# Four attentions in one kernel: where queries are projected, who copies them, and where the last output projections stand

## What was changed

In the narrow attentions VectorE copies out all turned tiles of PSUM bank 1 from the second key tile on (in L2 those of the first query tile as well), which ScalarE did before. In L2 the second query tile is projected into the bank of `scores1`, and ScalarE splits it before it copies the first tile; GpSimd zeroes the padded buffers only once the norm is done. In the wide attentions the last unit of L1 and the last two of L3 do the output projection of unit u-1 behind their scores and ahead of the turning; in L3 VectorE subtracts that unit's heads ahead of the masks. L1 takes the next norm's statistics before it is passed, also across the boundary of the two program groups, and the gated network normalises before it splits its first weights.

```diff
@@ Core
+    def take_statistics(self, t):
+        self.begun_ahead = True
+        self.nc.vector.bn_stats(self.stats[:, self.norms % 2, t, :], self.X[:, t, :]).then_inc(self.norm_sems[0], 1)
@@ LayerNorm
-        self.begun = False
+        self.begun, self.core.begun_ahead = self.core.begun_ahead, False
@@ Uses
-    def __init__(self, layer, name, uses):
-        self.tile = layer.bank(name)
+    def __init__(self, layer, name, uses, tile=None):
+        self.tile = layer.bank(name) if tile is None else tile
@@ gated_attention (L1), vector
-            after = core.norm_behind(ln)
             for t in BOTH:
                 add_out(UNITS - 1, t)
                 summed[1 - t].wait_empty(dve, "wo", UNITS - 1)
-                if after:
-                    after.vector_begin(t)
+                core.take_statistics(t)
             dve.sem_inc(core.passed[2], 1)
@@ gated_attention (L1), tensor
                 score(u, 2)
                 score(u, 3)
+                if not more:
+                    project_out(u - 1, 0)
                 turn_probs(u, 0)
                 turn_probs(u, 1)
...
                 linear_scores(u, 1)
+                if not more:
+                    project_out(u - 1, 1)
                 linear_scores(u, 2)
-                if u >= 1:
+                if u >= 1 and more:
                     project_out(u - 1, 0)
...
-                if u >= 1:
+                if u >= 1 and more:
                     project_out(u - 1, 1)
@@ narrow_attention (L0, L2)
-        summed = [Uses(L, "summed0", [("q", t) for t in BOTH] + [("wo",)]),
+        summed = [Uses(L, "summed0", [("q", t) for t in BOTH if rope or t == 0] + [("wo",)]),
                   Uses(L, "summed1", [("kv", t) for t in BOTH] + [("wo",)])]
+        queries_in = [summed[0], summed[0] if rope else Uses(L, "second", [("q", 1)], scores[1])]
...
-            return use[:2] == ("q", 1) and bank_of[use] == 1
+            return bank_of[use] == 1 and (use[1] == 1 or not rope and use[0] == "q")
@@ narrow_attention, gpsimd
+            pool.wait_ge(ln.xn_ready, ln.before + TPS)
             if rope:
-                pool.wait_ge(ln.xn_ready, ln.before + TPS)
                 pool.wait_ge(padded, 32)
             weights.zero(kT, zeroed)
@@ narrow_attention, vector
                 rotate(1, QUERIES, 1, 2)
+                dve.wait_ge(zeroed, SLOTS)
+                for use in uses("k", 1):
+                    if taken_by_vector(use):
+                        take_turned(dve, nc.vector.tensor_copy, use)
                 low_queries(1, 0, 2)
                 low_queries(1, 1, 2)
             else:
                 for t in BOTH:
                     low_keys(t)
                     low_queries(t)
-            dve.wait_ge(zeroed, SLOTS)
+                dve.wait_ge(zeroed, SLOTS)
+                for use in uses("q", 0) + uses("k", 1):
+                    if taken_by_vector(use):
+                        take_turned(dve, nc.vector.tensor_copy, use)
@@ narrow_attention, scalar
-            take_all("q", 0)
-            for part in range(2 if rope else 1):
-                high_queries(1, part, 2 if rope else 1)
+            if rope:
+                take_all("q", 0)
+                for part in range(2):
+                    high_queries(1, part, 2)
+            else:
+                high_queries(1)
+                take_all("q", 0)
             take_all("k", 1)
             take_all("q", 1)
@@ gated_ffn (L1), vector
+            ln.vector(dve)
             split_in(0)
-            ln.vector(dve)
@@ causal_attention (L3), vector
+                if u + AHEAD >= UNITS:
+                    split_heads(u - 1)
                 for h in range(GROUP):
                     mask_scores(u, h)
-                if u >= 1:
+                if 1 <= u < UNITS - AHEAD:
                     split_heads(u - 1)
@@ causal_attention (L3), tensor
                 score(u)
                 if u + AHEAD < UNITS:
                     project_q(u + AHEAD)
+                else:
+                    project_out(u - 1)
                 for pair in range(2):
                     turn_probs(u, pair)
-                if u >= 1:
+                if 1 <= u < UNITS - AHEAD:
                     project_out(u - 1)
```

More of the change, by code:

```diff
@@ L118, in __init__ @@
                           for name in ("stats", "moments", "log_var", "rstd", "xn")]
-        self.norm_tiles, self.norms, self.norm_of = 0, 0, {}
+        self.norm_tiles, self.norms, self.norm_of, self.begun_ahead = 0, 0, {}, False
         self.stats = ctx.enter_context(nc.sbuf_tensor("stats", [P, 2, TPS, 6], F32))
@@ L1546, in sources @@
                 return (x.rearrange("p (h d) -> p h d", d=HD) for x in (rotated[:, t, 0:QN], rotated[:, t, QN:NR]))
-            return (summed[0].tile.rearrange("p (h d) -> p h d", d=HD),
+            return (queries_in[t].tile.rearrange("p (h d) -> p h d", d=HD),
                     summed[1].tile[:, 0:HD].rearrange("p (h d) -> p h d", d=HD))
@@ L1658, in low_queries @@
                                                q_pad[:, t, here, 0:HD], ALU.mult, ALU.subtract)\
-                    .then_inc(split_ready[QUERIES] if rope else summed[0].emptied, 1)
+                    .then_inc(split_ready[QUERIES] if rope else queries_in[t].emptied, 1)
             def mask_scores(h):
@@ L1751, in high_queries @@
                 else:
-                    summed[0].wait_full(act, "q", t)
+                    queries_in[t].wait_full(act, "q", t)
                 for copy in (0, 1):
@@ L1820, in project @@
                 at, n = ((0, QN), (QN, QKV - QN))[k]
-                summed[k].wait_free(pe, ("q", "kv")[k], t)
+                bank = (queries_in[t], summed[1])[k]
+                bank.wait_free(pe, ("q", "kv")[k], t)
                 for c in range(C):
-                    last = nc.tensor.matmul(summed[k].tile[:, 0:n], ln.xT[:, c, t * P:(t + 1) * P],
+                    last = nc.tensor.matmul(bank.tile[:, 0:n], ln.xT[:, c, t * P:(t + 1) * P],
                                             w_qkv[:, c, at:at + n], start=(c == 0), stop=(c == C - 1))
-                last.then_inc(summed[k].filled, 1)
+                last.then_inc(bank.filled, 1)
             def turn_in(use):
@@ L1834, in turn_in @@
                 else:
-                    summed[0].wait_empty(pe, "q", t)
+                    queries_in[t].wait_empty(pe, "q", t)
                 bank.wait_free(pe, *use)
```

## What the kernel has to compute

```python
x = x + L0_attn(layernorm(x))   # 32 heads of 16, 8 kv heads, rotary, causal; biases
x = x + L0_ffn(layernorm(x))    # linear + 8 low-rank experts, routed by the sequence's mean
x = x + L1_attn(layernorm(x))   # 32 heads of 128, 8 kv heads: 0.5 * window softmax + 0.5 * gated linear
x = x + L1_ffn(layernorm(x))    # silu(gate) * up, hidden 1376, low-rank additions
x = x + L2_attn(layernorm(x))   # 32 heads of 16, one kv head, ALiBi, causal
x = x + L2_ffn(layernorm(x))    # linear + 4 experts, top 1
x = x + L3_attn(layernorm(x))   # 32 heads of 128, 8 kv heads, rotary, causal
x = x + L3_ffn(layernorm(x))    # linear + 8 experts, top 2

def attn(x):                    # common core of the attentions
    q, k, v = project(x)
    p = softmax(mask(q @ k.T / sqrt(d)))
    return (p @ v) @ Wo
```

## The kernel as it stood

| what | value |
|---|---|
| time, median of 3 (range) | 652.68 us (651.79 to 652.85) |
| profiled execution: time; span of its slowest core | 657.17 us; 654.7 us |
| spans of the 8 cores | 637.0 to 654.7 us |
| mean granted TensorE clock, per core | 0.925 to 0.973 |
| busy: TensorE, weight loads, VectorE, ScalarE, GpSimd | 588.1, 488.6, 443.6, 385.9, 87.1 us |
| end of L1 attention (last output projection to the next stage's first TensorE work) | 343.90 to 353.10 us |
| L2 attention's prologue (first projection to first score) | 424.72 to 444.44 us |
| last two units of L3 attention | 612.7 to 640.1 us |

### Its profile

How to read it: one execution, slowest core, us unless ns; L and a number is a source line. 1 busy time by engine, 2 the same in 40 slices (tenths; PEclk the granted TensorE clock), 3 DMA queues, 4 the chain that set the end, 5 groups by cost and what they waited for, 6 DMA issues and landing times. The chain is left out here.

```text
span 654.7 us, 10947 instructions; the slowest of 8 cores (637.0 to 654.7 us)
## 1 busy us (share of the span) xinstructions
PE 588.1 (90%) x3510; PEld 488.6 (75%) x3510; DVE 443.6 (68%) x1379; ACT 385.9 (59%) x1176; POOL 87.1 (13%) x105
## 2 busy tenths in 40 slices
PE   4899999978999989989867999888999899999876
PEld 2589975767888878878755899647985578988753
DVE  1678744777678878788854654418873679989743
ACT  1588831376868769577533643228982468778540
POOL 4501002213231333222200000100000000000000
PEclk9868888877899999999997999988999999999989
DMA  7500009557599999975352910200004866451100
GB/s 193 178 2 2 2 2 291 155 145 191 133 239 208 298 295 287 273 174 129 66 129 75 323 53 1 61 13 2 2 2 135 347 228 240 162 225 65 66 1 16
DMA packets 26168, 88.46 MB, mean 135 GB/s; under 512 B 9104, under 2 KB 11280, under 8 KB 20736
## 3 DMA queue, kind: packets, MB, share of 16 engines
q0 software_dynamic: 5360, 40.37, 24.0%
q1 hardware_dynamic: 20752, 47.40, 22.2%
HBM read 87.50 MB, written 0.26 MB: 134 GB/s over the span
## 5 line engine op out<-in xcount | busy, mean ns | idle before, releaser
L1769 ACT ACTIVATE L_attn_probs<-L_attn_masked,L_attn_neg_max 128x128 f32<-128x128 f32 (+1 forms) x128 | 57.7, 458 | 1.2 <-DVE L_attn_neg_max L1671 1.1
L1883 PE MATMUL L_attn_heads_out<-L_attn_probsT,L_attn_v_pad 128*128 128x128 f32 x384 | 58.1, 294 | 0.0
L1883 PEld LDWEIGHTS L_attn_heads_out<-L_attn_probsT,L_attn_v_pad 128*128 128x128 f32 x384 | 53.1, 211 | 0.0
L172 PE MATMUL L_attn_summed<-L_attn_weights_w_in_high,L_attn_xT_high 128*128 128x256 f32 (+1 forms) x128 | 46.9, 367 | 1.1 <-DVE L_attn_xT_low L846 1.0
L1671 DVE CUSTOM_DVE_ANT_0 L_attn_masked<-L_attn_scores,mask 128x128 f32<-128x128 f32 (+1 forms) x128 | 40.6, 354 | 10.6 <-PE L_attn_scores L1858 10.5
L172 PE MATMUL L_attn_summed<-L_attn_weights_w_in_low,L_attn_xT_high 128*128 128x256 f32 (+1 forms) x128 | 44.6, 348 | 0.0
L172 PE MATMUL L_attn_summed<-L_attn_weights_w_in_high,L_attn_xT_low 128*128 128x256 f32 (+1 forms) x128 | 44.5, 348 | 0.0
L1779 ACT COPY L_attn_probsT<-L_attn_turned 128x384 f32<-128x384 f32 x64 | 30.4, 475 | 14.0 <-PE L_attn_turned L1867 12.0
L1680 DVE TENSOR_SCALAR L_attn_probs<-L_attn_probs,L_attn_r_total 128x128 f32<-128x128 f32 (+1 forms) x128 | 36.2, 325 | 2.3
L1858 PE MATMUL L_attn_scores<-L_attn_kT,L_attn_qT 128*128 128x128 f32 (+1 forms) x128 | 35.0, 358 | 2.6 <-DVE L_attn_neg_max L1671 2.3
L1867 PE MATMUL L_attn_turned<-ident,L_attn_probs 128*128 128x128 f32 x192 | 35.5, 299 | 0.2
(11 more groups left out here) (293 smaller groups left out, 1736.8 us busy)
## 6 DMA issues: line engine op xcount, KB each, us to landing
L_attn_weights_w_in_high<-in_L_attn_w_in POOLq DMA_DIRECT2D x8, 1536.0 KB, 13.7
L_attn_weights_w_in<-in_L_attn_w_in SPq DMA_DIRECT2D x8, 1536.0 KB, 8.5
L_attn_weights_w_in_low<-in_L_attn_w_in POOLq DMA_DIRECT2D x7, 1536.0 KB, 11.9
_attn_weights_w_out_high<-in_L_attn_w_o POOLq DMA_DIRECT2D x8, 1024.0 KB, 10.2
L_attn_weights_w_out_low<-in_L_attn_w_o POOLq DMA_DIRECT2D x8, 1024.0 KB, 9.9
L_attn_weights_w_out<-in_L_attn_w_o SPq DMA_DIRECT2D x8, 1024.0 KB, 9.7
L_ffn_weights_w<-in_L_ffn_w SPq DMA_DIRECT2D x3, 1024.0 KB, 9.7
L_ffn_weights_w_in<-in_L_ffn_gate_w SPq DMA_DIRECT2D x1, 2752.0 KB, 24.5
```

What stands on the lines that cost most here:

```text
L172: last = nc.tensor.matmul(out, a, b, start=start and n == 0, stop=stop and n == len(pairs) - 1)
L1769: nc.scalar.activation(probs[:, k, SPAN[t]], masked[:, k, SPAN[t]], ACT.Exp, bias=neg_max[:, h, t:t + 1], scale=-1.0, accum_out=total[:, h ...
L1883: last = nc.tensor.matmul(heads_out[quarter % 2][:, t * P:(t + 1) * P], values, probsT[:, h % KEPT, block_at:block_at + P], start=(at == 0 ...
```

## Timing with the edit

Faster: a run takes 0.64% less time than it did.

| | before | after |
|---|---|---|
| time, median (range) of 19 runs each | 652.71 us (649.25 to 701.41) | 648.28 us (646.47 to 694.07) |
| ratio after / before | | 0.9936, 95% interval 0.9922 to 0.9951 |
| profiled execution: time; span of its slowest core | 657.17 us; 654.7 us | 650.48 us; 648.6 us |
| spans of the 8 cores | 637.0 to 654.7 us | 629.4 to 648.6 us |

The kernel is 4.4 us (0.6%) faster; 648.4 us was forecast. In some executions two or more cores ran with a mean granted clock near 0.93 and the kernel took some 8 us longer whatever its code, so beside each median over all runs of an experiment stands the median over its "undisturbed" runs, in which every core's clock was at least 0.94.

What follows compares the result with a forecast made beforehand. The prediction placed the change at the ends of stages, where TensorE waits, with middle units and all work unchanged. Four places sum 5.7 - 4.2 - 0.4 - 5.4 = -4.3, so 648.4 us, range 644.5 to 651.8.

Steps and rivals of the forecast that it cites:

- First wide attention: projection ahead of the turning: Last unit of the first wide attention: projection waits for low output weights, turning 3.3 us late, last weights' transfer 5 us later: +5.0.
- The other side of the forecast: First wide attention's longer wait drops the clock, costing 8 us, while the second wide attention gives only 3: 653.1 us.
- Statistics ahead of the boundary: End of the first wide attention: statistics taken before the stage is passed hold the next loads back 0.7 us.
- The forecast's reason: Gated network behind the first wide attention: it waits for the held-back loads, so its own shorter norm gives nothing.
- Narrow attention without rotation: L2's prologue: memset off the norm -1.0; second query projection without gap and detour about 1.8, shared copies -1.4 more; sum -4.2.
- The step that failed: L2's prologue: second query projection without its 1.0 us gap and detour, about 1.8 us; copies shared by two engines, -1.4 more.
- Second wide attention: Last two units: two waits of 2.18 us take in projections of 2.8 us; subtraction leaves the chain, clock falls less: -5.4.
- Rotated narrow attention: Rotated narrow attention: the shared copy gives -0.4 us, as queries wait for VectorE.

## Afterwards

### Why the prediction was right, and where its steps were off

**The main cause of the outcome.** The kernel went from 652.71 to 648.28 us (ratio 0.9936, 0.9922 to 0.9951) because the ends of two stages got shorter and that of one longer. Filling the last two waits of the second wide attention with an output projection gained most: alone it took the kernel before from 652.53 to 642.31 us (ratio 0.9919, 0.987 to 0.9967), 6.6 us by undisturbed runs. The changed prologue of the narrow attention without rotation gained 3.3 us alone by undisturbed runs; its ratio (0.998, 0.9929 to 1.003) does not exclude nothing, but in the traces its stage fell by 4.7 us and the norm ahead of it by 1.1. The first wide attention's new order gave back 3.9 us alone (ratio 1.0111, 1.0058 to 1.0164); with the early statistics the last part of that stage is 5.8 us longer in the changed kernel. The rotated narrow attention's part gave nothing that the time shows (ratio 1.0036, 0.9984 to 1.0088).

**Does it add up?** By undisturbed times 3.9 - 3.3 - 6.6 = -6.0 us. The whole change measured -4.4 us over all runs and, over 2 undisturbed later runs, -3.1. The interval of each part is some 3 us wide to either side, so the rest of 1.6 to 2.9 us may be noise. If it is real, the traces show two places for it, neither of them isolated: the early statistics (below), and the granted clock of 0.81 that cores 0 to 5 of the changed kernel's first trace had for 66 to 91 us in all and no trace of the parts had. It also fits that the slowest core pays most in the first wide attention: in two traces of the changed kernel the two cores with the longest last part there (43.3 to 43.8 us) have spans of 648.6 and 646.6, and 643.6 and 643.3 us, those with the shortest (36.2 to 37.5 us) 629.4 and 635.3, and 632.2 and 631.4 us.

**First wide attention: projection ahead of the turning, forecast +5.0 us. Mechanism and size right.** The forecast read that the projection would find its low weights still on the way: issue plus 8.7 us, where the scores end 2.3 us sooner. In the changed kernel the wait is there, 1.5 to 2.8 us by core, 7.9 to 9.2 us after the issue, and the turning comes 3.5 to 6.4 us after the scores instead of 1.0. It carries through the exponentials to the third linear product, behind which VectorE negates the last low weights: their transfer leaves 4.0 to 7.2 us later on all cores (19.7 to 22.9 us after the one before it; 15.7 with the old order). The final projection waits for it as before (1.9 to 3.5 us), so nothing is regained. On the five cores whose clock held it is 4.0 to 4.7 us, on the three where it fell 5.6 to 7.2. With the new order alone in the kernel before, the last part of the stage took 37.9 us against 32.9 to 33.3.

**The clock in it.** The other side of the forecast (8 us through a longer wait and a lower clock, 653.1 us in all) began but stayed small. In three traces with the new order the 8 matmuls behind the wait took 2.1 us at a granted clock of 1.00 on 13 cores, and 2.6 to 3.8 us at 0.50 to 0.77 on 11: up to 1.7 us. The length of the wait does not separate them: it was 1.5 to 2.3 us on the first and 1.6 to 2.8 us on the others. On the changed kernel's slowest core the turning and the first linear product behind were slower too (1.48 and 1.39 us against 1.17 and 1.13); the third was at full speed again (1.05 us for 8). A chance of such a drop belongs into a sum that puts a new wait in front of dense matmuls.

**Statistics ahead of the boundary, forecast +0.7 us and nothing back. Wrong in what follows from it.** From the last residual addition to TensorE's first work of the gated network it was 1.73 us on all cores before and 2.36 us in the changed kernel: +0.63, as forecast. TensorE starts there with eight warming matmuls, and what came next depends on their clock. Where it was 1.00 they took 2.8 us and the shorter norm did give something back: its turning came 5.02 us after the addition, against 5.40 before. But with the longer idle time ahead of them (3.09 us for 2.53) they ran at 0.50 on five of eight cores, the slowest among them. The view of the stretch of the warming matmuls, core 3 of the changed kernel:

```profile
352.70:357.90 5.20, 5.20 (x8) 2.68 (x9) 2.95 (x6) 3.14 (x5) 0.00 (x0) 0.50 0.70 191
```

And core 7 of the changed kernel:

```profile
341.80:344.30 2.50, 2.50 (x8) 1.33 (x9) 1.41 (x5) 2.45 (x5) 0.00 (x0) 1.00 0.50 122
```

At 0.50 they took 5.5 us and the turning came 7.6 us after the addition: +2.2. In three traces with the early statistics this happened on 9 of 24 cores; in five without them on none of 40, where the lowest was 0.62. From that addition to the next narrow attention's norm the median core took 69.4 to 71.3 us with them and 69.0 to 69.5 without. So the step cost between nothing and 2 us. The forecast's reason, that the network waits for its loads, held on part of the cores: ScalarE waited for the last small weights on three of eight in the changed kernel (0.6 to 4.1 us), not on the slowest.

**Narrow attention without rotation, forecast -4.2 us. The norm right; the rest not for the reason given.** The norm beside GpSimd's zeroing was read rightly: one tile took 1.616 us beside a 2.02-us memset and takes 0.547 us now, -1.07 for the forecast -1.0. The step that failed priced the rest at -3.2, 1.8 for the gap ahead of the second query projection and its detour and 1.4 for the shared copies, from one core. At an equal clock both together are worth 1.7 us: from the norm's turning to the first score it was 17.8 us on the cores before whose granted clock was 1.00 there, and it is 16.1 to 16.2 on all of them now. What the stage gained beyond that, up to its -4.7, is the clock. Before, six of the eight cores had a stretch at 0.50 within its way to the first score, which took 17.8 to 21.1 us, and core 2, from which the forecast was read, took 8.74 us at 0.61 for the first three projections, which took 5.38 us at 1.00 on core 0. All eight had one behind it too, where the stage took 55.4 to 57.1 us for the 54.7 that it takes now on seven of eight cores. With the new prologue the clock was 0.99 to 1.00 up to the first score on all 32 cores of four traces. That the new order keeps it up is shown; why is not. In the time the part gave 3.3 us alone, less than its trace.

The Trainium skill, "SBUF — State Buffer", section "SBUF: two separate sides", says that VectorE in its faster modes and GpSimd take a shared pair of ports as an exclusive lock for a whole instruction, so that the later one stands still. The trace agrees: the memset ran from 420.94 to 422.96 us, and the tile that was begun at 421.63 us ended 0.29 us after it, at 423.25; now that the memset stands behind the norm, no tile takes over 0.548 us.

**Second wide attention, forecast -2.4 and -3.0 us. Mechanism right, the split between the units off.** Before, VectorE's subtraction of the heads (0.69 us) stood in the softmax chain and TensorE idled 2.18 us, twice, and projected afterwards. Now scores and projection take 4.5 us together and the turning starts 0.4 us later than before, but the weighing comes 1.3 to 1.5 us behind the turning's start instead of 3.9 and 5.5. The projection reads what the subtraction writes, so the two moves go together and were not run apart. Net -2.0 in unit 6: the forecast left out those 0.4 us. Net -3.8 in unit 7: there the projection behind the wait ran at 0.63 us a matmul before (granted clock 0.63 over its 4.6 us), and at 0.39 to 0.40 us now. On the one core before whose clock held there the net is -2.2, so 1.6 of the 3.8 is the clock. Together -5.8 on the other cores, against -5.4 forecast; 6.6 us in the time, with an interval that holds both.

**Rotated narrow attention, forecast -0.4 us. Not seen.** From the norm's turning to the first score the median core took 21.2 to 22.1 us in four traces with the shared copy and 21.5 to 21.9 in four without. The first pair of traces showed this stage 7.7 us shorter, which would have been the largest term of all. It is not the change's: six cores of the trace before ran the heads at a granted clock of 0.79 to 0.81, 1.47 us a head for 1.23 at 0.96 to 1.00, and five kernels, three of which leave that stage's code untouched, show 78.7 to 79.4 us there. To compare one trace with one other would have credited the wrong part.

In sum the forecast 648.4 us met 648.28 us with the first wide attention's cost near its size, the two gains each too small beside the traces (4.2 for 5.8 and 5.4 for 5.8), both with a share of the clock that the forecast did not price, and a rest that went the other way. That the total is so much closer than its terms is luck.

### What to carry to other kernels

Work that an engine does behind a wait can be moved into the wait only if its own operands are there by then: in the second wide attention the projection's weights were already in place and moving it in the last two units gained 6.6 us, in the first the same move met a transfer that lands 8 to 9 us after its issue and cost 4. Before moving it, look up the issue of the last transfer that it reads, and follow what the moved wait holds back: here it held the very product behind which the next transfer is released. Put a number on each part from runs of that part alone or of the whole without it, compare a stage over several traces before crediting a change, and compare cores at an equal granted clock: of the 4.7 us that the narrow attention's stage gained, 1.7 were the order and the rest the clock.

### What the runs showed of the hardware that was not expected

- Granted clock of a third height. Besides stretches at full clock and at 0.50, six of eight cores of the trace before stood at 0.81 from 21 us on, on core 2 from 42.6 to 134.8 us without a break, in the densest loop (50.00 of 50 us busy).
- The same wait of the same program left the clock up on one core and not on another: with the new order alone, core 0 waited 1.53 us and its next 8 matmuls took 2.1 us at a granted clock of 1.00 (the 2.4 GHz level); core 4 waited 2.56 us and they took 3.6 us, 0.50 over 3.3 us of it (1.2 GHz). The length alone does not tell: in the changed kernel a core that waited 2.26 us stayed at 1.00 and one that waited 1.55 us fell to 0.53.
- A 1024-KB transfer issued by GpSimd that adds to its destination was felt by its reader 7.9 to 9.2 us after its issue over the eight cores of the changed kernel.
